# A two-layer graph network: prob and O two slots behind S and V, and 26 of the 64 prob tiles turned by VectorE blocks and a DRAM bounce

### What does this kernel compute?

```python
Q, K, V = x @ Wq, x @ Wk, x @ Wv
sc = where(adj == 0, -inf, Q @ K.T / 16)        # a row without neighbours: all 0
w = softmax(sc, axis=-1)
y = x + (w @ V) @ Wo + bo
x = (y - mean(y)) * rsqrt(var(y) + 1e-5) * gamma + beta   # input of layer 1, or the output
```

### What was edited?

O of item j, which was computed in slot j+1, is computed in slot j+2, from item 0 to item 58; from item 59 on it is slot j+1 again, so slot 60 has two. Prob gets two buffers, V and x_bias three. For items 8, 9, 12, 13, ..., 56, 57 (26 items, all of layer 1) TensorE's four transposes are gone: VectorE turns blocks, SP writes them to DRAM and reads them back, ScalarE takes the high part of what was read, and GpSimd, in VectorE's place, the low part. All 32 layer-0 results take the block way now. Eight items of layer 0 come before the first of layer 1, where six did. The two reciprocals of an item become one instruction, and so do the two means; the add of epsilon goes from GpSimd to VectorE. The result of a layer-0 item and the new read-back tile lie in the weights' buffers.

```diff
 def item_order(graphs):
-    order = [(0, b) for b in range(6)] + [(1, 0), (1, 1)]
-    for b in range(6, graphs, 2):
-        order += [(0, b), (0, b + 1), (1, b - 4), (1, b - 3)]
-    return order + [(1, b) for b in range(graphs - 4, graphs)]
+    order = [(0, b) for b in range(8)] + [(1, 0), (1, 1)]
+    for b in range(8, graphs, 2):
+        order += [(0, b), (0, b + 1), (1, b - 6), (1, b - 5)]
+    return order + [(1, b) for b in range(graphs - 6, graphs)]
...
+    EXTRA = 59
+    BY_BLOCKS = [k for k in range(8, 58) if k % 4 in (0, 1)]
...
+    def turn_slot(j):
+        return j + 2 if j < EXTRA else j + 1
+    def y_slot(j):
+        return turn_slot(j) + 1
...
# SP, at the end of a slot
+                if by_blocks(it):
+                    i, r = rank(it) % 2, rank(it)
+                    sp.wait_ge(p_blocks_done, r + 1)
+                    if r >= 2:
+                        sp.wait_ge(p_lo_done, r - 1)
+                    sp.dma_start(p_bounce_in[i], p_blocks[:]).then_inc(p_bounced[i], DMA)
+                    sp.wait_ge(p_bounced[i], (r // 2 + 1) * DMA)
+                    for b in range(QUADS):
+                        sp.dma_start(quads(p_mid[i])[b * QUAD:(b + 1) * QUAD], p_bounce_out[i][b]
+                                     ).then_inc(p_loaded[i], DMA)
...
# PE
             def slot(k):
-                it, before = item(k), item(k - 1)
+                it = item(k)
+                for old in turned(k):
+                    if k == old.n + 2 and not by_blocks(old):
+                        turn(old)
                 project_next(k)
...
-                if before is not None:
-                    wait_items(pe, prob_done, before)
-                    transpose4(ps_pt, prob).then_inc(pt_psum, 1)
+                for old in turned(k):
+                    if k == old.n + 1 and old.n != EXTRA:
+                        turn(old)
...
-                for n in next_x(k):
-                    if n in UNTURNED:
-                        transpose_mid(item(n), n)
                 if k > 0:
                     scores_and_values(it, k)
...
+                for old in turned(k):
+                    if k == LAST:
+                        average_beside_last(old)
                     else:
+                        average(old)
...
# ACT
+            def high_half_of_pt(it):
+                if by_blocks(it):
+                    act.wait_ge(p_loaded[rank(it) % 2], (rank(it) // 2 + 1) * DMA * QUADS)
+                    wait_items(act, o_psum, it, lag=1)
+                    nc.scalar.activation(by_block(pt_hi), of_blocks_2(p_mid[rank(it) % 2]),
+                                         ACT.Copy).then_inc(pt_hi_done, 1)
+                    return
...
# DVE, end of slot k
+                if by_blocks(it):
+                    blocks_of_prob(it)
                 low_half(it, v_hi_done, ...)
...
+            def blocks_of_prob(it):
+                wait_items(dve, prob_done, it)
+                if rank(it) > 0:
+                    dve.wait_ge(p_bounced[(rank(it) - 1) % 2], ((rank(it) - 1) // 2 + 1) * DMA)
+                turn_blocks(p_blocks, prob[it.n2]).then_inc(p_blocks_done, 1)
...
# POOL
+            def low_half_of_pt(it):
+                wait_items(pool, pt_hi_done, it)
+                nc.gpsimd.tensor_tensor(by_block(pt_lo), of_blocks_2(p_mid[rank(it) % 2]), by_block(pt_hi).bitcast(F32),
+                                        ALU.subtract).then_inc(p_lo_done, 1)
...
             def slot(k):
+                it = item(k)
+                for old in normal_early(k):
+                    deviation(old)
                 for n in next_x(k):
                     if x_first(n, k):
+                        low_half_of_x(item(n))
+                for old in turned(k):
+                    if by_blocks(old):
+                        low_half_of_pt(old)
...
+                bias_of_x(it, k)
+                for old in at(beta_slot, k):
+                    add_beta(old)
```

More of the change, by code:

```diff
@@ L70, in gnn_two_layers @@
     LAST = ITEMS - 1
-    PAIRED = range(8, 60)
-    BORROWED = range(60, 62)
+    PAIRED = range(10, 62)
+    OTHER_H = (58, 59, 62, 63)
     QUADS, QUAD = 4, 32
-    TURNED = range(4, B - 2)
-    IN_PLACE = range(6, 58)
-    UNTURNED = [k for k, (layer, b) in enumerate(ORDER) if layer == 1 and b not in TURNED]
+    IN_PLACE = range(0, 57)
+    EXTRA = 59
+    BY_BLOCKS = [k for k in range(8, 58) if k % 4 in (0, 1)]
+    TURNS = [sum(j not in BY_BLOCKS for j in range(k + 1)) for k in range(ITEMS)]
     SCALE = -1.0 / float(D) ** 0.5
@@ L85, in item @@
         return Item(layer, n=k, b=b, n2=k % 2, n8=k % 8, b4=b % 4,
[L86 to L89, removed]
+                    n3=k % 3, b2=b % 2, b6=b % 6, round=b // 4, mask=b % 8, out_due=b // 2 * DMA)
     def wait_items(eng, sem, it, lag=0):
@@ L94, in wait_items, with at, turned, summed @@
             eng.wait_ge(sem, it.n + 1 - lag)
+    def turn_slot(j):
+        return j + 2 if j < EXTRA else j + 1
+    def y_slot(j):
+        return turn_slot(j) + 1
+    def at(slot_of, k):
+        return [item(j) for j in range(ITEMS) if slot_of(j) == k]
+    def turned(k):
+        return at(turn_slot, k)
+    def summed(k):
+        return at(y_slot, k)
+    def prompt(j):
+        return j > EXTRA
+    def normal_early(k):
+        return [it for it in at(lambda j: y_slot(j) + 1, k) if not prompt(it.n)]
+    def normal_late(k):
+        return [it for it in summed(k) if prompt(it.n)]
+    def beta_slot(j):
+        return y_slot(j) + 1
+    def mid_blocks(k):
+        return [it for it in at(lambda j: beta_slot(j) + 1, k) if it.layer == 0]
+    def mid_read(k):
+        return [it for it in at(lambda j: max(beta_slot(j) + 1, POS[1, ORDER[j][1]] - 7), k) if it.layer == 0]
+    def by_blocks(it):
+        return it.n in BY_BLOCKS
+    def rank(it):
+        return BY_BLOCKS.index(it.n)
     def next_x(k):
-        if k < 5:
+        if k < 7:
             return [k + 2]
@@ L156, in gnn_two_layers @@
         mask = [sb(f"mask{i}", [P, LC, L], BF16) for i in range(8)]
-        x_mid = [sb(f"x_mid{i}", [P, LC, D]) for i in range(4)]
+        x_mid = [w_in[l, w] for l, w in [(0, w) for w in FACTORS] + [(1, "WqT"), (1, "WkT")]]
+        p_mid = [w_in[1, "WvT"], w_in[1, "Wo"]]
         x_out = [sb(f"x_out{i}", [P, LC, D]) for i in range(2)]
@@ L160, in gnn_two_layers, with in_dram @@
         xt_mid = [sb(f"xt_mid{i}", [P, QUADS, P]) for i in range(2)]
[L161 to L163 removed]
+        p_blocks = sb("p_blocks", [P, QUADS, P])
+        def in_dram(name, count):
+            return [nc.dram_tensor(f"{name}{i}", [QUADS, QUAD, QUADS, P], F32, kind="Internal").ap()
+                    for i in range(count)]
+        bounce, p_bounce = in_dram("bounce", 4), in_dram("p_bounce", 2)
+        bounce_in, p_bounce_in = ([t.rearrange("a i b e -> (a i) b e") for t in u] for u in (bounce, p_bounce))
+        bounce_out, p_bounce_out = ([t.rearrange("a i b e -> b i a e") for t in u] for u in (bounce, p_bounce))
         xt_hi_all, xt_lo_all = sb("xt_hi", [P, 8, DC, L], F32R), sb("xt_lo", [P, 8, DC, L], F32R)
         xt_hi, xt_lo = ([t[:, i] for i in range(8)] for t in (xt_hi_all, xt_lo_all))
[L167 to L169 removed]
+        v_hi = [sb(f"v_hi{i}", [P, LC, D], F32R) for i in range(3)]
+        v_lo = [sb(f"v_lo{i}", [P, LC, D], F32R) for i in range(3)]
+        prob = [sb(f"prob{i}", [P, LC, L]) for i in range(2)]
         pt_hi = sb("pt_hi", [P, LC, L], F32R)
         pt_lo = sb("pt_lo", [P, LC, L], F32R)
[L172 removed]
+        x_bias = [sb(f"x_bias{i}", [P, LC, D]) for i in range(3)]
         y = [sb(f"y{i}", [P, LC, D]) for i in range(2)]
@@ L208, in gnn_two_layers @@
         stored = [sem(f"stored{i}") for i in range(2)]
-        bounced = [sem(f"bounced{i}") for i in range(2)]
+        bounced = [sem(f"bounced{i}") for i in range(4)]
         turned_loaded = [sem(f"turned_loaded{i}") for i in range(2)]
         blocks_done = sem("blocks_done")
+        p_bounced = [sem(f"p_bounced{i}") for i in range(2)]
+        p_loaded = [sem(f"p_loaded{i}") for i in range(2)]
+        p_blocks_done, p_lo_done = sem("p_blocks_done"), sem("p_lo_done")
         warm_set, ident_zero, ident_done, consts_done, gamma_done = (
@@ L330, in slot @@
                     load(adj_in[old.b4], adj_rows[old.b + 4], adj_loaded[old.b4])
[L331 to L337, removed]
@@ L338, in slot @@
-                if mid is not None and mid.layer == 0 and mid.turned:
-                    sp.wait_ge(bounced[mid.b2], mid.due)
+                for mid in mid_blocks(k):
+                    sp.wait_ge(blocks_done, mid.b + 1)
+                    if mid.b >= 4:
+                        wait_items(sp, xt_lo_done, item(POS[1, mid.b - 4]))
+                    sp.dma_start(bounce_in[mid.b4], blocks[mid.b2][:]).then_inc(bounced[mid.b4], DMA)
+                for done in at(beta_slot, k):
+                    if done.layer == 1:
+                        sp.wait_ge(out_done, done.b + 1)
```

(189 more changed lines are left out.)

159 lines of the change are left out of this document (71 added, 88 removed).

### Where does the old version spend its time?

One profiled execution on the slowest core, in us unless ns is written; L12 is line 12 of the kernel. 1 busy time (PEld: TensorE's weight loads), 2 busy tenths in 40 slices (PEclk: granted clock), 3 DMA queues, 4 the chain that ended last, 5 costly groups with the idle time before them and its releaser, 6 DMA issues.

```text
span 410.8 us, 8250 instructions
## 1 busy us (share of the span) xinstructions
PE 401.0 (98%) x2330; PEld 350.6 (85%) x2330; DVE 344.7 (84%) x1166; ACT 323.8 (79%) x963; POOL 295.5 (72%) x319
## 2 busy tenths in 40 slices
PE   8999999999999999999999999999999999999992
PEld 7998988888888888888888888888888888889982
DVE  1478988988898898889889888888989888897987
ACT  3467878887897888888788888878888888787774
POOL 0636666687787868878786886878688687766654
PEclk9999999999999999999999999999999999999999
DMA  7974111623536053453615245261533612030012
GB/s 245 326 248 130 51 53 50 195 83 106 186 103 204 29 167 120 127 178 103 204 43 179 89 127 181 97 191 59 159 113 106 203 60 96 28 103 27 26 40 90
DMA packets 56652, 50.60 MB, mean 123 GB/s; under 512 B 4384, under 2 KB 53280, under 8 KB 56608
## 3 DMA queue, kind: packets, MB, share of 16 engines
q1 hardware_dynamic: 56608, 50.09, 38.8%
HBM read 34.87 MB, written 15.20 MB: 122 GB/s over the span
## 4 chain that ended last, share of the span: by engine, by line
PE 93%; DVE 3%; ACT 1%; issue 1%; POOL 0%; POOLq 0%; DVEq 0%
PE ps_sv L487 41%; PE ps_h L429 18%; PE ps_o L378 12%; PE ps_xt L378 9%; PE ps_pt L362 6%; PE ps_h L378 3%; DVE centred L724 1%; PE ps_xt L411 1%; PE ps_sv L460 1%; DVE y L761 1%; DVE v_lo L705 1%; ACT square L601 1%; PE ps_xt L362 1%; PE ps_sv L401 0%; PE ps_o L401 0%
## 5 line engine op out<-in xcount | busy, mean ns | idle before, releaser
L487 PE MATMUL ps_sv<-hc_hi,xt_lo 128*128 128x512 f32 x252 | 104.4, 414 | 0.0
L644 ACT ACTIVATE prob<-ps_sv,neg_max 128x256 f32<-128x256 f32 x128 | 60.8, 475 | 49.6 <-DVE neg_max L749 49.4
L487 PE MATMUL ps_sv<-hc_hi,xt_hi 128*128 128x512 f32 x252 | 98.8, 392 | 0.0
L487 PE MATMUL ps_sv<-hc_lo,xt_hi 128*128 128x512 f32 x252 | 98.2, 390 | 0.0
L909 POOL TENSOR_TENSOR x_out<-normal,beta 128x512 f32<-128x512 f32 x30 | 38.6, 1288 | 34.5 <-ACT normal L611 34.5
L611 ACT ACTIVATE normal<-centred,rstd 128x256 f32<-128x256 f32 x124 | 56.6, 507 | 3.7 <-issue 2.9
L487 PEld LDWEIGHTS ps_sv<-hc_hi,xt_hi 128*128 128x128 f32 x252 | 47.3, 188 | 10.9
L705 DVE TENSOR_TENSOR v_lo<-ps_sv,v_hi 128x512 fp32r<-128x512 f32 x64 | 44.2, 690 | 14.1 <-ACT v_hi L651 14.0
L487 PEld LDWEIGHTS ps_sv<-hc_lo,xt_hi 128*128 128x128 f32 x252 | 47.6, 189 | 8.1
L487 PEld LDWEIGHTS ps_sv<-hc_hi,xt_lo 128*128 128x128 f32 x252 | 47.4, 188 | 7.7
L749 DVE CUSTOM_DVE_ANT_0 ps_sv<-ps_sv,mask 128x256 f32<-128x256 f32 x128 | 53.1, 416 | 0.0
(11 more groups left out here) (137 smaller groups left out, 1161.4 us busy)
## 6 DMA issues: line engine op xcount, KB each, us to landing
xt_in<-in_x_t_dram SPq DMA_DIRECT2D x32, 256.0 KB, 3.0
adj_in<-in_adj_dram SPq DMA_DIRECT2D x32, 256.0 KB, 5.3
x_in<-in_x_dram SPq DMA_DIRECT2D x32, 256.0 KB, 5.1
out_dram<-x_out SPq DMA_DIRECT2D x30, 256.0 KB, 3.3
bounce<-blocks SPq DMA_DIRECT2D x26, 256.0 KB, 2.1
xt_mid<-bounce SPq DMA_DIRECT2D x104, 64.0 KB, 2.0
w_WqT<-in_L_WqT_dram SPq DMA_DIRECT2D x2, 256.0 KB, 4.4
w_WkT<-in_L_WkT_dram SPq DMA_DIRECT2D x2, 256.0 KB, 4.9
```

Source lines behind the costliest of these rows:

```text
L487: last = nc.tensor.matmul(ps_sv[it.n2][:, c, :, :], u[:, f, rows], h_and_c(w, k, f), start=(i == 0), stop=(i == len(terms) - 1))
L644: last = nc.scalar.activation(prob[:, c, :], ps_sv[it.n2][:, c, 0, :], ACT.Exp, scale=-1.0, bias=neg_max[it.n2][:, c:c + 1], accum_out=row ...
```

### How fast was the old version?

| | before |
|---|---|
| median of 3 runs | 413.77 us |
| the profiled execution | 412.87 us |
| its span | 410.8 us |
| PE busy | 401.0 us (98%), 2330 matmuls |
| DVE, ACT, POOL busy | 344.7 (84%), 323.8 (79%), 295.5 us (72%) |
| PE's share of the chain that ended last | 93% |
| mean DMA rate | 123 GB/s |
| bounce write, 256 KB, issue to landing | 2.1 us (median of 26) |
| bounce read, 64 KB, issue to landing | 2.0 us (median of 104) |

### What happened to the run time?

The edit cost 5.0% of the run time.

The changed kernel takes 434.0 us (median of 4 runs, 431.95 to 436.82) against 413.6 us before: a ratio of 1.050, 95% interval 1.047 to 1.053. It is slower.

The account below looks back on a forecast made before the run. TensorE was taken to bound the kernel: 413.8 us less 13.4 (10.9 for 26 items of prob, 2.5 for six layer-0 results) gave a floor of 400.4; with 1 to 2 us of stalls, 401.5 us was predicted, range 398.5 to 408.5.

Parts of the forecast that it names:

- 13.4 were predicted: TensorE's removed transposes: 10.9 us for 26 items of prob and 2.5 us for six layer-0 results, off 413.8 us.
- stalls of 0.1 us per quad, 1 to 2 us over the kernel: Waits between the engines, expected to add 0.1 us per four slots, 1 to 2 us over the kernel.
- TensorE bounds the middle, and a group of four transposes is worth 0.42 us.: Middle slots: TensorE busy 24.10 of 24.10 us; each group of transposes removed saves some 0.42 us, 10.9 for 26 items.
- The bounce, 2.1 and 2.0 us, has more than a slot.: Prob's way through DRAM, 2.1 and 2.0 us, was claimed to fit, with more than a slot of time available.
- VectorE stays near 21 us of four slots.: VectorE: a block transpose of 0.70 us replaces prob's low half at about equal cost; near 21 us of about 23.2.
- GpSimd's chain ahead of O.: In slots taking a bounced prob, GpSimd's deviation and two low halves, some 3.3 us, precede O, reached about 4.2 us in.
- The six layer-0 results by blocks save 2.5 us.: Layer 0: the six results still turned by TensorE, 24 transposes, were worth 2.5 us more at the same price.
- The way to the other side: GpSimd, or ScalarE's read-back wait, misses O by 0.6 us or more in 26 slots: 416 us; chance of slower 0.10.
- the floor of 400.4: Whole kernel: 413.8 us less 13.4 for the removed transposes, with TensorE's other work staying.

### Why was the prediction wrong?

**The main cause.** A bounced prob arrives too late for O, above all the second of two in a row. SyncE, which issues every transfer in order, is still busy with the bounce of the first and with the slot's other transfers when the second's blocks are ready: its write was issued 1.6 to 4.4 us late in 12 of 13 pairs. TensorE, which had no gap in the middle before, waited 18.5 us for such operands, and its mean granted clock fell from 0.998 to 0.976. Shown by the runs: with no prob bounced the kernel took 415.8 us, so the bounce accounts for 18.2 us of the 434.0; with only the second prob's write and reads issued first in their slot it took 425.9, 8.1 us less than 434.0. With only the first of each pair bounced, four middle slots took 23.48 us, against 25.23 with both and 24.07 before; the whole kernel then took 418.6 us, held up at one place where a write was issued 3.3 us late. With only the second bounced it took 415.2. With the transfers in the new order the waits were still 10.6 us; a second cause, on VectorE, follows below.

**Where the 21 us went** (spans of 410.8 and 431.8 us). The saving came, and more than that was lost. TensorE's busy time fell by 3.7 us although 16.6 us of it ran at half clock; at full clock it would have fallen by some 12.0 us, an estimate, where 13.4 were predicted. Against that stand 24.7 us more of idle time and the 8.3 us that the half clock cost. The prediction had put "stalls of 0.1 us per quad, 1 to 2 us over the kernel" (a quad is four slots) for all of this; in the middle the idle time alone was 11.4 of 195 us, some 1.5 us of four slots.

**TensorE bounds the middle, and a group of four transposes is worth 0.42 us.** Right: with the first prob of each pair bounced four slots took 0.44 us less than with none. The gain was there to be had.

**"The bounce, 2.1 and 2.0 us, has more than a slot."** This step failed. It took the two landings, 4.1 us, for the whole way and left out the engine that issues them. From blocks ready to the landing of the last read it took 5.4 to 7.1 us where the write was issued at once, and 7.4 to 9.8 us in the 12 pairs where the write of the second was late; a slot is 6.0 us. The way is the write's issue and landing, four reads at 1.75 us of issue, their landing, and whatever SyncE had ahead of it. What SyncE issues and waits for in a group of four slots was never summed. That the transfers themselves grew slower with the traffic (67.4 MB instead of 50.6) explains little: the write of a prob landed in 2.4 us and its reads in 2.0 (medians).

**VectorE stays near 21 us of four slots.** This step failed too: it was busy 369.4 us instead of about 345. The add of epsilon, moved to VectorE, took 0.51 us on average where the undisturbed one takes 0.16, and the merged mean 0.33 where it takes 0.17. The 28 adds and 24 means that the timeline shows drawn out between 40 and 400 us all end within 0.06 us of the end of a GpSimd instruction; as 128x1 the add of epsilon takes 0.15 us at most, and the reciprocal, of 128x2 too, never over 0.16 us. The Trainium skill, page SBUF — State Buffer, section "Who interferes with whom", has the rule: VectorE in a mode with two ports and GpSimd share a pair of ports, "Whoever issues first gets the shared pair for the whole instruction; the other **fully blocks** (not throttle)". The trace agrees, with durations up to 1.26 us, about one GpSimd instruction of 1.29. The page VectorE: DVE Perf Modes of the Trainium skill, section "Mode 2×_2P — use both read ports for one tensor", gives that mode to `tensor_scalar` with source and destination in SBUF and an outermost non-unit dimension that is even (or odd and equal in both). The 128x2 form meets that, and the trace agrees in that these instructions were drawn out as 128x2 and never as 128x1. On the time it is the second cause: with both instructions as 128x1 alone three runs took 435.6 to 436.9 us and one 428.0, a gain of 6 us at most; with the second prob's transfers first as well, 418.7 instead of 425.9.

**GpSimd's chain ahead of O.** The prediction's worry was that GpSimd has some 3.3 us of work in a row (deviation and two low halves) before O. It was placed wrongly. GpSimd was the last releaser of nearly every stall, but it had stood idle 26.2 us for ScalarE's high half before these low halves.

**The six layer-0 results by blocks save 2.5 us.** Not seen in the time: without any bounced prob the kernel is 0.5% slower than before instead of 0.6% faster. TensorE's idle time there is 15.0 us against 9.8 before: it idles 3.2 us where the layer-1 items begin, and 3.4 us of work at half clock follow. That the read-back of the first layer-0 results is what is late there is read from one trace, not tried; the order of eight items first may share in it.

**The way to the other side** (ScalarE's wait for the read-back makes O late, 0.6 us in each of 26 slots, 416 us) was the right kind at the wrong size: 14 slots were late, nine of them by 1.0 to 2.5 us, and four of these waits were followed by work at half clock that cost another 6.6 us.

**What stays open.** With the second prob's transfers first and the two short instructions as 128x1, 418.7 us is still 18 over the floor of 400.4. The middle of that kernel has 0.5 us less per four slots than before, and its waits lie at the start, in the first groups and where layer 0 ends; of those none was taken away by itself. That the clock fell because of the waits is a reading of their order in the timeline. Whether the 128x1 form alone gains some us was left by runs too far apart.

### To carry to other kernels

A transfer's path starts at its issuing engine: add up what that engine issues and waits for per period, in program order, and read the delay between "data ready" and "issue" rather than between issue and landing. When the last releaser of a stall is a compute engine that stood idle itself, follow the chain back to the first link that was late. An engine that never idles has no slack for a late operand; here waits of 18.5 us came with 6.6 us more that were lost at half clock.

### Unexpected of the hardware

- A VectorE instruction on 128x2 elements can take 1.26 us, eight times its undisturbed 0.16, while GpSimd is at work (the add of epsilon); as two of 128x1 each took 0.15 us at most. Merging two small instructions into one made them dearer: the means went from 13.9 us for 128 to 21.0 us for 63.
- Four reads of 64 KB mostly cost SyncE 1.75 us of issue, nearly as much as the 2.0 us that each takes to land, and a write of 256 KB kept it for 2.0 to 3.1 us from issue to landing.
- Around the end of one wait of 4.3 us on TensorE the granted clock was 0.50 for the whole 5 us of a window, though TensorE was busy for 3.49 of them.
